# The inverse root of six norms: one power on POOL, or a root on ACT and a correction on DVE

### What is the reference?

```python
def _gn(v, G=32, eps=1e-05):          # before L0_conv and L1_conv
    g = v.reshape(B_, H_, W_, G, C_ // G)
    m = jnp.mean(g, axis=(1, 2, 4), keepdims=True)
    s = jnp.var(g, axis=(1, 2, 4), keepdims=True)
    return ((g - m) / jnp.sqrt(s + eps)).reshape(v.shape)

def _ln_t(v, eps=1e-05):              # before L2_attn, L2_ffn, L3_attn, L3_ffn
    m = jnp.mean(v, axis=-1, keepdims=True)
    s = jnp.var(v, axis=-1, keepdims=True)
    return (v - m) / jnp.sqrt(s + eps)

x = x + L0_conv(_gn(x)); x = x + L1_conv(_gn(x)); t = tokens(x)
t = t + L2_attn(_ln_t(t)); t = t + L2_ffn(_ln_t(t))
t = t + L3_attn(_ln_t(t)); t = t + L3_ffn(_ln_t(t))
```

### Which lines change?

The six roots move to POOL, which raises variance plus epsilon to the power of minus one half. DVE's inversion and correction go, and its scaling multiply reads `root` itself. ACT loses its six roots and the four loads of their table. POOL works in order, so each root stands at a fixed place among its other work.

```diff
 # POOL
+            def spread_root(n, width):
+                pool.wait_ge(sem("spread"), n)
+                tt(root[:, 0:width], stat[:, 2 * width:3 * width], powers[:, 0:1].to_broadcast([P, width]), ALU.pow).then_inc(sem("root"), 1)
+                pool.wait_ge(sem("root"), n)
...
+            spread_root(1, C)
             pool.wait_ge(sem("p0_in"), 16)
             for w, name in ((wf, "Wf"), (wg, "Wg"), (wh, "Wh")):
...
             pool.wait_ge(sem("u_rows"), 1)
+            spread_root(2, C)
             inverse_root(aff[:, 3:4], aff[:, 0:1])
...
+            spread_root(3, HH)
             pool.wait_ge(sem("hker_ready"), C // 2)
             nc.gpsimd.memset(negm[:, :, :, :], 0.0).then_inc(sem("zeroed"), 1)
+            spread_root(4, HH)
+            spread_root(5, HH)
             pool.wait_ge(sem("zp_ready"), 1)
...
             pool.wait_ge(sem("experts_split"), 1)
+            spread_root(6, HH)
             pool.wait_ge(sem("gates"), 1)
 # ACT
-            def spread_root(n, of):
-                act.wait_ge(sem("spread"), n)
-                nc.scalar.activation(root[:, 0:of.shape[1]], of, ACT.Sqrt).then_inc(sem("root"), 1)
 # DVE
-            def rsqrt(ins, v, y, a):
+            def rsqrt(ins):
                 roots[0] += 1
                 ins.then_inc(sem("spread"), 1)
                 dve.wait_ge(sem("root"), roots[0])
-                link(V.reciprocal(y, root[:, 0:y.shape[1]]))
-                link(V.tensor_tensor(a, y, y, ALU.mult))
-                link(V.tensor_tensor(a, a, v, ALU.mult))
-                link(V.scalar_tensor_tensor(y, a, -3.0, y, ALU.add, ALU.mult))
...
-                return V.scalar_tensor_tensor(heads_of(dst[:, :]), heads_of(ctr[:, :]), -0.5, over_c(stat[:, 0:HH]),
-                                              ALU.mult, ALU.mult)
+                return V.tensor_tensor(heads_of(dst[:, :]), heads_of(ctr[:, :]), over_c(root[:, 0:HH]), ALU.mult)
```

More of the change, by code:

```diff
@@ L608, in load_table @@
                 nc.scalar.activation(table[:, calls[0]:calls[0] + 1], table[:, 0:1], function)
-            def spread_root(n, of):
-                act.wait_ge(sem("spread"), n)
-                nc.scalar.activation(root[:, 0:of.shape[1]], of, ACT.Sqrt).then_inc(sem("root"), 1)
-            of_channels, of_tokens = stat[:, 2 * C:3 * C], stat[:, 2 * HH:3 * HH]
             act.wait_ge(sem("pool_chain"), 3)
-            load_table(ACT.Sqrt)
-            spread_root(1, of_channels)
             load_table(ACT.Exp)
@@ L665, in _ @@
             nc.scalar.copy(mask1[:, 1, :], col["batch_mask"]).then_inc(sem("uT_high"), 1)
-            spread_root(2, of_channels)
             for kind in range(4):
@@ L734, in _ @@
             nc.scalar.copy(uv3[:, :, :], ps[:, 4:8, P:P + C]).then_inc(sem("uv3"), 1)
-            spread_root(3, of_tokens)
             act.wait_ge(sem("turned"), 4)
@@ L747, in _ @@
             nc.scalar.copy(lT4[:, :, :].rearrange("p k n -> p (k n)"), ps[:, 7, :]).then_inc(sem("lin_out_ready"), 1)
-            spread_root(4, of_tokens)
             act.wait_ge(sem("stu_ps"), 1)
             nc.scalar.copy(c4[:, :, :].rearrange("p b n -> p (b n)"), ps[:, 2, :]).then_inc(sem("stu_ready"), 1)
-            spread_root(5, of_tokens)
             load_table(ACT.Exp)
@@ L804, in _ @@
                     out_rows((k - OUT3) // 8)
-            load_table(ACT.Sqrt)
             out_rows(B - 1)
-            spread_root(6, of_tokens)
             act.wait_ge(sem("x5_ready"), 1)
@@ L1302, in group_norm @@
                 dve.wait_ge(sem("gn_var"), n + 1)
-                rsqrt(V.tensor_scalar(stat[:, 2 * C:3 * C], ps[:, 7, C:2 * C], EPS, None, ALU.add),
-                      stat[:, 2 * C:3 * C], stat[:, C:2 * C], stat[:, 3 * C:4 * C])
+                rsqrt(V.tensor_scalar(stat[:, 2 * C:3 * C], ps[:, 7, C:2 * C], EPS, None, ALU.add))
             roots = [0]
-            def rsqrt(ins, v, y, a):
+            def rsqrt(ins):
                 roots[0] += 1
@@ L1340, in token_norm @@
                 link(V.tensor_reduce(stat[:, HH:2 * HH], heads_of(sq[:, :]), AX_X, ALU.add))
-                rsqrt(V.tensor_scalar(stat[:, 2 * HH:3 * HH], stat[:, HH:2 * HH], 1.0 / C, EPS, ALU.mult, ALU.add),
-                      stat[:, 2 * HH:3 * HH], stat[:, 0:HH], stat[:, 3 * HH:4 * HH])
-                return V.scalar_tensor_tensor(heads_of(dst[:, :]), heads_of(ctr[:, :]), -0.5, over_c(stat[:, 0:HH]),
-                                              ALU.mult, ALU.mult)
+                rsqrt(V.tensor_scalar(stat[:, 2 * HH:3 * HH], stat[:, HH:2 * HH], 1.0 / C, EPS, ALU.mult, ALU.add))
+                return V.tensor_tensor(heads_of(dst[:, :]), heads_of(ctr[:, :]), over_c(root[:, 0:HH]), ALU.mult)
             def split_twice(dst, signal):
@@ L1357, in _ @@
             group_norm(0, x0)
-            link(V.scalar_tensor_tensor(heads_of(norm[:, :]), heads_of(ctr[:, :]), -0.5,
-                                        stat[:, C:2 * C].unsqueeze(1).to_broadcast([P, HH, C]), ALU.mult, ALU.mult))
+            link(V.tensor_tensor(heads_of(norm[:, :]), heads_of(ctr[:, :]),
+                                 root[:, 0:C].unsqueeze(1).to_broadcast([P, HH, C]), ALU.mult))
             split_twice(norm4, "gn_out")
@@ L1413, in _ @@
             group_norm(1, x1)
-            link(V.scalar_tensor_tensor(heads_of(y1[:, :]), heads_of(ctr[:, :]), -0.5,
-                                        stat[:, C:2 * C].unsqueeze(1).to_broadcast([P, HH, C]), ALU.mult, ALU.mult))
+            link(V.tensor_tensor(heads_of(y1[:, :]), heads_of(ctr[:, :]),
+                                 root[:, 0:C].unsqueeze(1).to_broadcast([P, HH, C]), ALU.mult))
             dve.wait_ge(sem("p1_in"), 16)
```

### Where does the old version spend its time?

One profiled execution on the slowest core, in us unless ns is written; L12 is line 12 of the kernel. 1 busy time (PEld: TensorE's weight loads), 2 busy tenths in 40 slices (PEclk: granted clock), 3 DMA queues, 4 the chain that ended last, 5 costly groups with the idle time before them and its releaser, 6 DMA issues.

```text
span 401.3 us, 7363 instructions
## 1 busy us (share of the span) xinstructions
PE 343.7 (86%) x2977; PEld 207.5 (52%) x2977; DVE 261.7 (65%) x526; ACT 177.0 (44%) x368; POOL 70.0 (17%) x144
## 2 busy tenths in 40 slices
PE   1486288997997886969999999999999999998991
PEld 0373264463364454934695555555555555553470
DVE  4685769997044287250006368899898998984767
ACT  2575319514276041100002327676767677665231
POOL 4873000007020010000000000212121111223405
PEclk9956669999899689578998999999999999999986
DMA  7800000000122000000000000000000000000000
GB/s 241 372 1 2 0 1 0 0 2 2 32 92 100 12 2 2 3 0 0 0 2 0 2 2 2 2 2 2 2 2 2 2 2 2 2 2 2 0 2 27
DMA packets 5046, 9.27 MB, mean 23 GB/s; under 512 B 2322, under 2 KB 2962, under 8 KB 4626
## 3 DMA queue, kind: packets, MB, share of 16 engines
q1 hardware_dynamic: 5012, 8.79, 6.2%
HBM read 8.51 MB, written 0.54 MB: 23 GB/s over the span
## 4 chain that ended last, share of the span: by engine, by line
PE 65%; DVE 17%; POOL 5%; DMA 4%; ACT 3%; SPq 3%; issue 3%; POOLq 0%; DVEq 0%; ACTq 0%
PE ps L1143 17%; PE ps L1164 9%; PE ps L1116 8%; PE ps L963 5%; DMA x<-mix_shifted 3%; PE ps L841 3%; PE ps L1155 3%; SPq L455 2%; PE ps L1149 2%; PE ps L1137 2%; PE ps L1010 2%; PE ps L1035 2%; POOL arena L597 1%; DVE wT L1372 1%; PE ps L932 1%
## 5 line engine op out<-in xcount | busy, mean ns | idle before, releaser
L1617 DVE TENSOR_REDUCE negm<-ps 128x2 f32<-128x512 f32 x128 | 85.6, 676 | 18.5 <-PE ps L1143 17.4
L774 ACT ACTIVATE probT<-ps 128x512 f32<-128x512 f32 x128 | 69.5, 595 | 39.9 <-PE ps L1149 39.9
L1149 PE MATMUL ps<-zmax,wq 32*128 32x256 f32 x512 | 75.7, 400 | 0.0
L1143 PE MATMUL ps<-wq,zr 32*128 32x256 f32 x512 | 75.4, 400 | 0.0
L1143 PEld LDWEIGHTS ps<-wq,zr 32*128 32x128 f32 x512 | 47.4, 184 | 27.6 <-DVE negm L1617 14.9
L1149 PEld LDWEIGHTS ps<-zmax,wq 32*128 32x128 f32 x512 | 47.9, 184 | 2.2 <-issue 1.2
L581 POOL TENSOR_TENSOR o<-raw,recipT 128x256 f32<-128x256 f32 x32 | 23.5, 734 | 122.3 <-DVE recipT L1639 102.1
L841 PE MATMUL ps<-inv,pack_c 128*128 128x512 f32 (+2 forms) x108 | 40.8, 517 | 0.9 <-DVE stat L1341 0.9
L1164 PE MATMUL ps<-probT,zp 128*32 128x256 f32 x512 | 40.5, 389 | 0.8 <-ACT raw L780 0.8
L1116 PE MATMUL ps<-u,arena 128*128 128x512 f32 (+42 forms) x128 | 32.9, 420 | 1.1 <-DVE u L1595 1.1
L1116 PEld LDWEIGHTS ps<-u,arena 128*128 128x128 f32 x128 | 22.0, 199 | 12.2 <-issue 7.4
(11 more groups left out here) (333 smaller groups left out, 561.5 us busy)
## 6 DMA issues: line engine op xcount, KB each, us to landing
pack_p<-in_p SPq DMA_DIRECT2D x1, 1372.5 KB, 11.6
fwd<-in_fwd SPq DMA_DIRECT2D x1, 1024.0 KB, 8.9
inv<-in_inv SPq DMA_DIRECT2D x1, 1024.0 KB, 13.6
fwd<-mix_shifted SPq DMA_DIRECT2D x4, 256.0 KB
x<-mix_shifted SPq DMA_DIRECT2D x4, 256.0 KB
kq_fwd<-in_kq_fwd SPq DMA_DIRECT2D x1, 768.0 KB, 6.8
mphi<-in_mphi SPq DMA_DIRECT2D x1, 512.0 KB, 12.0
pack_c<-in_c SPq DMA_DIRECT2D x1, 351.5 KB, 5.2
```

Source lines behind the costliest of these rows:

```text
L774: nc.scalar.activation(probT3[:, h % 8, :], ps[:, 3 + h % 3, :], ACT.Exp, scale=float(C) ** -0.5).then_inc(sem("exp3"), 1)
L1143: return mm(ps[:, h % 3, t * N:(t + 1) * N], zr[r, q // 4 * N + t * P:q // 4 * N + (t + 1) * P], wq[r, q % 8, :], start=True, stop=True, t ...
L1149: return mm(ps[:, 3 + h % 3, c * N:(c + 1) * N], wq[r, q % 8, c * P:(c + 1) * P], zmax3[r, q % 2, :], start=True, stop=True, tile_position ...
L1617: V.tensor_reduce(negm[:, h // 4 % 2, :, 32 * (h % 4)], ps[:, h % 3, :].rearrange("p (t n) -> p t n", t=2), AX_X, ALU.max, negate=True).th ...
```

### What were the times without the change?

| | |
|---|---|
| time, median of 3 runs | 403.36 us (398.07 to 403.49) |
| profiled execution | 403.04 us, span 401.3 us |
| mean granted clock of PE | 0.907 |
| busy: PE, DVE, ACT, POOL | 343.7, 261.7, 177.0, 70.0 us |
| chain that ended last | PE 65%, DVE 17%, POOL 5%, DMA 4%, ACT 3% |

### What did the forecast say?

One serial DVE chain was taken to bound each norm's end. Width-free powers would gain 3.1 us; with 0.04 us per further column the steps lose 1.8 us, about what hand-off gains can hide: 404.0 us, range 399.0 to 413.0.

### Did it help?

Slower: a run takes 3.9% more time than it did.

The kernel now takes 417.39 us (median of 4 runs, 415.91 to 418.96), against 402.4 us for the kernel before, measured beside it. The ratio is 1.0394, with a 95% interval of 1.0305 to 1.0483: 12 to 19 us more. Every ratio here is taken between the runs that lie within 1.5% of the fastest of their kernel, so it is not the quotient of the two medians beside it. The profiled execution spans 416.9 us, 15.6 us more than the one before.

What follows compares the result with a forecast made beforehand.

Steps and rivals of the forecast that it cites:

- within 2%: Outcome class for the whole kernel's time against the kernel before, given chance 0.66; slower by over 2% had 0.28.
- the price of a further column: Power on POOL at the six norms: 0.04 us per further column, 0.6 us over tokens, 1.2 us over channels.
- the prediction's own sum: Six root steps: each further column's price less the gain, 0.46 us over tokens (four), 0.64 us over channels (two).
- A loss of 1.8 us: Six root steps together: tokens lose 4 x 0.14 us and channels 2 x 0.6 us.
- The gain in hand-offs: At the six norms: said to be able to hide about the 1.8 us loss, so likeliest 404 us.
- The way to clearly slower: At the six norms' powers: every column pays the whole 0.38 us, 43 us more, 446 us.
- The path: End of each of six norms: one serial DVE chain sets it, PE has only clock-keeping matmuls, each root nanosecond counts.
- The hand-off: Root step in the image norms' form, DVE to POOL and back: 0.91 us, of which the one-column power is 0.57 us.
- POOL's late preparation: Weight splitting behind the first norm: some 5 us later, last product ready at 32.1 us, PE reads at 38.8 us.
- ACT's table loads: On ACT, off the path: the dropped loads end before its next wait does, so worth nothing.

### Why was the prediction wrong?

The prediction was 404.0 us, with a range of 399 to 413 us, and it took "within 2%" for the likeliest. The kernel took 417.39 us, 1.0394 times the time before (1.0305 to 1.0483).

- **The main cause: the power on POOL takes 0.157 us for each further column.** It takes 0.55 us on one column, 2.90 us on 16 and 5.42 us on 32, and DVE waits for all of it in each of six norms. The six steps from adding epsilon to the scaling multiply grew from 8.64 to 24.63 us in all, 16.0 us, and the span by 15.6 us. With a plain multiply in the power's place as the only difference (0.22 and 0.24 us instead of 2.90 and 5.42 us, the inverse root left out), the kernel took 394.07 us, which is 0.9883 of the time before (0.9838 to 0.9927).
- **The step that failed is the price of a further column.** The rows before had the power on one column only, 0.38 us dearer than a plain operation. The prediction saw that no row told whether this is paid once or by column, and guessed a tenth of it, 0.04 us, for each further column. It is 0.157 us, four times as much. Put into the prediction's own sum: 4 x (15 x 0.157 - 0.46) + 2 x (31 x 0.157 - 0.64) = 16.0 us, which is what the steps show. The other terms of that sum, 0.46 us and 0.64 us for what the hand-off gains, stand.
- **The forecast did not follow from its own sum.** A loss of 1.8 us on 403.36 us is 405.2 us and not 404.0 us. The gain in hand-offs was already taken off in the 1.8 us and could not hide it a second time. This is 1 us of a miss of 13.4 us.
- **The way to clearly slower was right in kind.** That was a price paid by every column. It took 0.38 us for every column and came to 43 us more; some 0.4 of that price is paid. Between a tenth and the whole there was no row to choose by, and a range that owned up to this would have reached well above 413 us.
- **The path was right.** The prediction had each norm end in one serial chain, on which every nanosecond of the root counts. Nothing on another engine hid the longer step: DVE was idle for 5.60 us at the first norm and 3.08 us at the last, released by POOL's power each time. PE, which was to have only clock-keeping matmuls there, does run 2 us of matmuls on `g` during the second norm's step, but in the trace after they end 4 us before the power does.
- **The hand-off was right.** Read off the image norms, signalling POOL and waiting for it was 0.91 - 0.57 = 0.34 us on top of the power. It came to 3.25 - 2.90 = 0.35 us over tokens and 5.79 - 5.42 = 0.37 us over channels. It is shorter than ACT's root with the inversion and three corrections of DVE, and this gain is real: with the plain multiply the six steps are 5.1 us shorter than before.
- **POOL's late preparation cost nothing, though it was later than forecast.** The prediction had POOL's preparation of weights, which stands behind the first root, move back by some 5 us and still be in time. Its first weights were split from 14.27 us on, not from 5.21 us, so 9 us late and not 5, and done at 17.95 us, more than 3 us before PE used them. Its last product was ready at 40.70 us and PE read it at 42.9 us. In a kernel with the splitting put ahead of the first power, the ratio to the time before was 1.0404 (1.0322 to 1.0486), against 1.0394 without, and PE's first matmuls on the weights began at 21.33 us, against 21.30 us.
- **ACT's table loads, put at nothing, show no worth.** The kernel with the plain multiply has none of the loads for the root either, and its gain of 4.7 us (2.9 to 6.5) is already covered by the 5.1 us of its shorter steps. The interval leaves room for some 2 us either way.

The Trainium skill, "GPSIMD Engine Reference", section 3.1, has a two-operand add at about 2.6 cycles per element and 4497 ns for 2048 columns, which is 2.2 ns per column by an estimate from that figure. This case agrees for a plain multiply: 734 ns on 256 columns (a multiply of the last attention) and 215 ns on 16 (the multiply in the power's place) give (734 - 215) / 240 = 2.2 ns. The power's 157 ns per column is some 70 times that, so the price of a plain operation on POOL said nothing of the price of a power over many columns.

### What carries over to other kernels?

A duration at one size gives no slope. Where an instruction is to be taken at 16 or 32 times the size that the trace shows, let the range reach from "paid once" to "paid for every column", or find a second size before choosing. On POOL a power suits a single value in each partition (0.55 us); over 16 and more columns ACT's root with DVE's correction was the faster (1.37 against 3.25 us for the step). Between the two, an estimate from 0.39 us and 0.157 us for each column, with 0.35 us for the hand-off, puts the power level with the 1.37 us at some 4 columns; no run had a width between 1 and 16. And the hand-off to POOL is cheap: a plain operation there, signalled and waited for, cost 0.57 us from the start of DVE's instruction before it to that of the one behind it.

### What did the runs show of the hardware that was not expected?

The power's time hardly varies with its data here: those on 16 columns, on the variances of four layers, lie between 2.89 and 2.91 us in the kernel that has the power in these four norms only.

A longer wait can also come with a lower clock behind it. After the third token norm PE runs 128 small matmuls on the result. PE keeps itself busy during the norm with a fixed number of filler matmuls (L833, L841 before), and they now end before the norm does. Timeline of PE and stretches (busy us and count of PE, PEld, DVE, ACT and POOL, granted clock of PE, DMA share, GB/s), after:

```profile
220.53 5.32 PE L833 MATMUL ps<-inv,pack_c 128*128 128x512 f32 x12
229.15 5.37 PE L1120 MATMUL ps<-pack_c,norm 128*32 128x128 f32 x128 [3.30 <-DVE norm L1329]
```
```profile
228.40:235.00 6.60, 5.86 (x130) 5.40 (x130) 2.19 (x3) 1.11 (x2) 0.00 (x0) 0.74 0.01 2
```

The same of the kernel before:

```profile
218.25 3.70 PE L1128 MATMUL ps<-pack_c,norm 128*32 128x128 f32 x128 [0.33 <-DVE norm L1343]
```
```profile
217.50:222.00 4.50, 4.17 (x130) 3.56 (x130) 2.19 (x3) 1.17 (x3) 0.00 (x0) 1.00 0.01 4
```

PE is idle for 3.30 us instead of 0.33 us, the granted clock of the stretch behind it averages 0.74 of the full 2.4 GHz, between its two levels of 1.2 and 2.4 GHz, instead of 1.00, and the matmuls take 5.37 us instead of 3.70 us. Of the 3 us more of idle time the longer step is 1.9 us (3.32 against 1.44 us); the rest is that the fillers themselves took 5.32 us instead of 6.44 us, at a granted clock of 1.00 instead of 0.82. In the kernel that has the power over channels only, the fillers take 5.32 us too, PE is idle for 1.42 us, and the clock stays at 1.00 and the matmuls at 3.70 us. From this norm to the next one it takes 162.7 to 163.0 us in the three traces in which the tokens have the power, and 161.3 us in the three others (the kernel before, the one with a plain multiply in the power's place, and the one with the power over channels only). This 1.5 us is part of the rest of the span, where other stretches gave as much back: from the first token norm to the second it took 21.18 us before and 18.02 us after, with a granted clock of 0.76 and 0.91. That one doesn't follow the token norms' root: it took 21.17 us with the power over tokens only and 21.99 us with the power over channels only, and what sets it stays open. A longer row of fillers was not tried either, so that the idle time itself costs the 1.5 us is argued from the six traces and not shown by a run that changes it alone.
